# Attention stage of a two-layer kernel: the row norm on ScalarE, block scales by another VectorE form, and four VectorE steps at other places of the order

## What was changed

Five things change in `attention_phase`, and the output stays the same function of the inputs.

1. The normed row `xn = (x - mean) * rstd` is no longer made on VectorE with a subtract and a multiply. ScalarE makes it, as `Identity(x * rstd + shift)`, and GpSimd supplies `shift = -mean * rstd` in one more small instruction behind `rsqrt`, after a wait on its own result (`scale_done`). On ScalarE it stands between `new_values_hi` and the exponential. GpSimd waits in addition until ScalarE has read the pair of `rstd` and `shift` two rows earlier.
2. The block scales of the tiles (L95) are made by `scalar_tensor_tensor` with a tensor `wleast` of 1e-30 (128x16) in place of a second immediate. GpSimd sets `wleast` once, and VectorE and ScalarE wait for it at the stage's start.
3. `gathered` and `moments` of an odd batch b (for row b + 3) stand within `project_lo`: the two sums after step 1, the moments after step 4.
4. `tile_rounded(b+1)` of an odd batch stands after step 6 of `project_lo`, and `tile_blocks(b+2)` after step 7, its last.
5. `moments` waits until `rstd` and `shift` of two rows earlier are done.

The diff, with declarations cut:

```diff
+def mx_scales_by(dve, st, src, amax, scale, inv, least):
+
+    st.did(dve.tensor_reduce(amax, blocks(src), axis=AX.X, op=ALU.max, apply_absolute_value=True))
+    st.settle()
+    st.did(dve.scalar_tensor_tensor(out=scale, in0=amax, scalar=1.0 / FP8_MAX, in1=least, op0=ALU.mult, op1=ALU.max))
     st.settle()
     st.did(dve.reciprocal(inv, scale))
     st.settle()
...
+                pool.memset(wleast[:, :], MX_EPS).then_inc(const_set, 1)
+                pool.wait_ge(const_set, 6)
 
                 def norm(n):
                     k = n % 2
                     pool.wait_ge(stat_done, n + 1)
                     apart(pool)
-                    rsqrt(pool, st, rstd[:, k:k + 1], mv[:, k, 1:2], power[:, :], rstd_done)
+                    if n >= 2:
+                        pool.wait_ge(xn_done, n - 1)
+                        apart(pool)
+                    rsqrt(pool, st, rstd[:, k:k + 1], mv[:, k, 1:2], power[:, :], scale_done)
+                    pool.wait_ge(scale_done, n + 1)
+                    pool.tensor_scalar(shift[:, k:k + 1], mv[:, k, 0:1], rstd[:, k:k + 1], -1.0,
+                                       ALU.mult, ALU.mult).then_inc(rstd_done, 1)
...
+                def norm(n):
+                    k = n % 2
+                    act.wait_ge(rstd_done, n + 1)
+                    if n >= 1:
+                        act.wait_ge(x_ps, n)
+                    act.activation(xn[:, :], row_of(n), ACT.Identity, scale=rstd[:, k:k + 1],
+                                   bias=shift[:, k:k + 1]).then_inc(xn_done, 1)
+                act.wait_ge(const_set, 6)
                 values_hi(0)
                 for n in range(NB):
+                    norm(n)
                     rows_hi(n)
...
                     new_values_hi(b)
+                    if b + NB < B:
+                        norm(b + NB)
                     act.wait_ge(nmax_done, b + 1)
...
                 def moments(n):
                     k = n % 2
+                    if n >= 2:
+                        dve.wait_ge(rstd_done, n - 1)
                     st.did(dve.bn_stats(stats[:, k, :], row_of(n)))
                     st.settle(alone=True)
                     dve.bn_aggr(mv[:, k, :], stats[:, k, :]).then_inc(stat_done, 1)
-
-                def norm(n):
-                    k = n % 2
-                    dve.wait_ge(rstd_done, n + 1)
-                    dve.wait_ge(stat_done, n + 1)
-                    if n >= 1:
-                        dve.wait_ge(x_ps, n)
-                    dve.tensor_scalar(xn[:, :], row_of(n), mv[:, k, 0:1], rstd[:, k:k + 1],
-                                      ALU.subtract, ALU.mult).then_inc(xn_done, 1)
...
-                    mx_scales(dve, st, wsrc[n % 3][:, :], wamax[:, :], wscale[n % 2][:, :], winv[:, :])
+                    mx_scales_by(dve, st, wsrc[n % 3][:, :], wamax[:, :], wscale[n % 2][:, :], winv[:, :],
+                                 wleast[:, :])
...
                         dve.tensor_tensor(w[:, LO, q % DC, :], bank[4 + q % 4][:, 0:NB * S],
                                           w[:, HI, q % DC, :], ALU.subtract).then_inc(qk_lo, 1)
+                        if q == 1 and t >= 1:
+                            if_row(gathered, t * NB - 1 + AHEAD)
+                        if q == 4 and t >= 1:
+                            if_row(moments, t * NB - 1 + AHEAD)
+                        if q == 6 and t >= 1:
+                            tile_rounded(t * NB)
+                        if q == 7 and t >= 1:
+                            tile_blocks(t * NB + 1)
...
                     new_values_lo(b)
-                    if b + NB < B:
-                        norm(b + NB)
                     inverse(b)
...
                         add(b - 1)
-                    if i == NB - 1 and t + 1 < GR:
-                        project_lo(t + 1)
-                    if b + AHEAD < B:
-                        gathered(b + AHEAD)
-                        moments(b + AHEAD)
-                    if b + 1 < B:
+                    if i == NB - 1:
+                        if t + 1 < GR:
+                            project_lo(t + 1)
+                    else:
+                        if_row(gathered, b + AHEAD)
+                        if_row(moments, b + AHEAD)
                         tile_rounded(b + 1)
-                    if b + 2 < B:
-                        tile_blocks(b + 2)
+                        if b + 2 < B:
+                            tile_blocks(b + 2)
```

More of the change, by code:

```diff
@@ L95, in mx_scales @@
     st.did(dve.tensor_scalar(scale, amax, 1.0 / FP8_MAX, MX_EPS, ALU.mult, ALU.max))
+    st.settle()
+    st.did(dve.reciprocal(inv, scale))
+    st.settle()
+def mx_scales_by(dve, st, src, amax, scale, inv, least):
+    st.did(dve.tensor_reduce(amax, blocks(src), axis=AX.X, op=ALU.max, apply_absolute_value=True))
+    st.settle()
+    st.did(dve.scalar_tensor_tensor(out=scale, in0=amax, scalar=1.0 / FP8_MAX, in1=least, op0=ALU.mult, op1=ALU.max))
     st.settle()
@@ L1350, in attention_phase @@
         wscale = [sb(f"awscale{n}", [P, D // MXB]) for n in range(2)]
-        wamax, winv = sb("awamax", [P, D // MXB]), sb("awinv", [P, D // MXB])
+        wamax, winv, wleast = (sb(f"aw{n}", [P, D // MXB]) for n in ("amax", "inv", "least"))
+        shift = sb("ashift", [S, 2])
         crow_in, x3_out, got = ([sem(f"{n}{k}") for k in range(2)] for n in ("crow_in", "x3_out", "got"))
@@ L1357, in attention_phase @@
         stat_done, rstd_done, xn_done = sem("astat_done"), sem("arstd_done"), sem("axn_done")
+        scale_done = sem("ascale_done")
         x_ps, xg_hi, xg_lo = sem("x_ps"), sem("xg_hi"), sem("xg_lo")
@@ L1464, in _ @@
                 pool.memset(prob[:, KEYS:], 0.0).then_inc(const_set, 1)
-                pool.wait_ge(const_set, 5)
+                pool.memset(wleast[:, :], MX_EPS).then_inc(const_set, 1)
+                pool.wait_ge(const_set, 6)
                 def norm(n):
@@ L1561, in tile_hi @@
                                    ).then_inc(w_hi, 1)
-                act.wait_ge(const_set, 5)
+                def norm(n):
[6 more added lines that the diff above has]
+                act.wait_ge(const_set, 6)
                 values_hi(0)
                 for n in range(NB):
+                    norm(n)
                     rows_hi(n)
@@ L1662, in tile_lo, with if_row @@
                                       w[:, HI, :, at * P:at * P + P], ALU.subtract).then_inc(w_lo, 1)
+                def if_row(work, n):
+                    if n < B:
+                        work(n)
                 def project_lo(t):
@@ L1693, in add @@
                                              in1=row, op0=ALU.mult, op1=ALU.add).then_inc(x3_done, 1)
+                dve.wait_ge(const_set, 6)
                 tile_blocks(0)
@@ L1702, in _ @@
                     moments(n)
-                    if n >= 1:
-                        norm(n - 1)
                     if n >= 2:
```

## What the kernel has to compute

```python
x = x + tanh(g_xattn[0]) * L0_xattn(layernorm(x), ctx, ...)      # a decayed sum over ctx
x = x + tanh(g_ffn[0])   * L0_ffn(layernorm(x), ...)             # 16 experts, top 2, and a shared one
x = x + tanh(g_xattn[1]) * L1_xattn(layernorm(x), ctx, ctx, wq, wk, wv, wo)
x = x + tanh(g_ffn[1])   * L1_ffn(layernorm(x), gate_w, up_w, down_w)
```

```python
q, k_new, v_new = xn @ wq.T, xn @ wk.T, xn @ wv.T
k, v = concat(ctx, k_new), concat(ctx, v_new)                    # 461 keys for a batch
attn = softmax(q @ k.T * 512 ** -0.5)
out = (attn @ v) @ wo.T
```

```python
scales = max(max_abs / 448, 1e-30)                               # one for each 32 elements
q = (blocks / scales).astype(float8_e4m3fn)
w = q * scales
```

## The kernel as it stood

| what | value |
|---|---|
| median of the runs | 2240.69 us (2239.47 to 2241.76, 3 runs) |
| the profiled execution, own time | 2237.67 us |
| its span | 2235.8 us |
| granted clock of TensorE over the span | 0.942 of full speed |
| TensorE busy | 1924.2 us, 86% |
| VectorE busy | 1517.3 us, 68% |
| ScalarE busy | 586.8 us, 26% |
| GpSimd busy | 831.8 us, 37% |
| first and last projection of the attention loop after the first one | 886.57 us and 1384.93 us from the span's start |

### Its profile

One profiled execution on the slowest core, in us unless ns is written; L12 is line 12 of the kernel. 1 busy time (PEld: TensorE's weight loads), 2 busy tenths in 40 slices (PEclk: granted clock), 3 DMA queues, 4 the chain that ended last, 5 costly groups with the idle time before them and its releaser, 6 DMA issues. The chain is left out here.

```text
span 2235.8 us, 36387 instructions
## 1 busy us (share of the span) xinstructions
PE 1924.2 (86%) x12995; PEld 1167.9 (52%) x13071; DVE 1517.3 (68%) x2603; ACT 586.8 (26%) x1149; POOL 831.8 (37%) x665
## 2 busy tenths in 40 slices
PE   3527899989699947898888889599999999999998
PEld 1214555455577735676777767344444444444443
DVE  1176677652588855878787787377777777777774
ACT  0121221221466633333333333111111111111110
POOL 0154424430232344546455554133333333333332
PEclk8757999999899978999999999899999999999999
DMA  9573412210888857656565654233233233322322
GB/s 316 187 246 95 142 48 99 98 49 24 270 271 278 276 154 145 149 139 151 135 164 130 163 139 84 78 87 74 66 72 69 63 69 70 70 66 61 70 62 51
DMA packets 360950, 278.29 MB, mean 124 GB/s; under 512 B 249414, under 2 KB 278086, under 8 KB 360592
## 3 DMA queue, kind: packets, MB, share of 16 engines
q1 hardware_dynamic: 350704, 255.40, 42.8%
q0 software_dynamic: 10144, 21.53, 3.4%
HBM read 164.32 MB, written 60.34 MB: 100 GB/s over the span
## 5 line engine op out<-in xcount | busy, mean ns | idle before, releaser
L2138 PE MATMUL bank<-gateT,xqT 128*128 128x512 bf16 x1150 | 266.6, 381 | 26.9 <-DMA xqT<-mxb 20.8
L2138 PE MATMUL bank<-upT,xqT 128*128 128x512 bf16 x1200 | 275.3, 379 | 0.0
L2152 PE MATMUL bank<-downT,mhT 128*128 128x512 bf16 x1200 | 269.1, 381 | 6.6 <-DMA mhT<-hb 6.6
L2138 PEld LDWEIGHTS bank<-gateT,xqT 128*128 128x128 bf16 x1200 | 117.5, 98 | 167.9 <-DMA xqT<-mxb 20.9
L2019 POOL TENSOR_TENSOR hq<-hr,hscale 128x1024 f32<-128x1024 f32 x50 | 95.6, 1913 | 292.7 <-DVE hr L2100 292.7
L2152 PEld LDWEIGHTS bank<-downT,mhT 128*128 128x128 bf16 x1200 | 117.9, 98 | 150.0 <-DMA mhT<-hb 7.1
L2138 PEld LDWEIGHTS bank<-upT,xqT 128*128 128x128 bf16 x1200 | 117.4, 98 | 141.6
L2090 DVE TENSOR_TENSOR hraw<-mact,bank 128x512 f32<-128x512 f32 x100 | 68.3, 683 | 128.3 <-ACT mact L2053 128.3
L1841 PE MATMUL bank<-wT,oT 128*100 128x512 bf16 x384 | 97.7, 409 | 57.8 <-issue 55.2
L2053 ACT ACTIVATE mact<-bank 128x512 f32<-128x512 f32 x100 | 59.3, 593 | 320.9 <-PE bank L2138 320.9
L1280 PE MATMUL bank<-xsT,gu 128*128 128x256 bf16 (+1 forms) x1152 | 130.1, 275 | 14.8 <-DVE gu L1195 14.0
(11 more groups left out here) (246 smaller groups left out, 3607.2 us busy)
## 6 DMA issues: line engine op xcount, KB each, us to landing
crow<-in_ctx SPq DMA_DIRECT2D x32, 512.0 KB, 6.8
arow<-in_ctx SPq DMA_DIRECT2D x32, 512.0 KB, 5.6
gu_raw<-in_L_ffn_w_gate SPq DMA_DIRECT2D x16, 704.0 KB
gu_raw<-in_L_ffn_w_up SPq DMA_DIRECT2D x16, 704.0 KB
slots_d<-zeros SPq DMA_DIRECT2D x4, 2048.0 KB, 13.7
xs<-slots_d SPq DMA_DIRECT2D x16, 512.0 KB, 4.8
down_raw<-in_L_ffn_w_down SPq DMA_DIRECT2D x16, 512.0 KB
eout_d<-eo SPq DMA_DIRECT2D x32, 256.0 KB, 2.1
```

Of the source, the lines that this page charges most:

```text
L2138: ins = pe.matmul(bank[2 * u + v][:, :], xqT[k][:, a, c, :], w[:, h, c, i0:i0 + D], start=n == 0, stop=n == 11)
L2152: ins = pe.matmul(bank[6 + k][:, :].rearrange("p (r q) -> p r q", r=4), hT[j][:, a, c, :], downT[:, h, 2 * j + c // 4:16:4, c % 4, :], sta ...
```

## A guess before measuring

TensorE was taken to bound the projection and VectorE's list the rest. A pair of 31.64 us, 3.96 off the mean, gave 55.4 us over fourteen pairs, plus 1.4 at the ends: 56.8 off, 2184 us, range 2165 to 2208.

## On the chip

New time over old: 0.967, so faster.

The changed kernel takes 2167.14 us (2163.56 to 2168.17, 4 runs) against 2240.08 us beside it: a ratio of 0.967, 95% interval 0.965 to 0.969, so 73 us less. The forecast was 2184 with a range of 2165 to 2208: the direction and the range held, the gain was 16 us larger than the likeliest case.

The account below looks back on a forecast made before the run.

Parts of the forecast that it names:

- What bounds the kernel: Attention loop: TensorE limits the projection (8.4 us), VectorE's list the other 27, until TensorE's 30.9 us a pair are the limit.
- The moved work costs nothing: Even half: 3.04 us of sums, moments and rounding go into the projection, hidden by VectorE's 5.8 us of waits there.
- Even half: From the projection's start to LO of the probabilities: 16.9 us in place of 20.15, 3.25 us gained a pair.
- Odd half: From LO of the probabilities to the next projection: 14.7 us in place of 15.19, 0.45 us gained a pair.
- Ends of the stage: First pair, prologue and last pair of the attention stage: 0.5, 0.6 and 0.3 us gained, 1.4 in all.
- the rival in which TensorE is the limit: Odd half: L1650 does not meet the second L1477, so the pair is 30.9 us; 2174 us, chance 0.23.
- The rival of scales still locked out: Odd half: L95 shut out through GpSimd's small instructions and L1495, pair about 33.0 us; 2203 us, chance 0.17.
- The one with table switches: ScalarE loads tables around norm and exponential, two switches a batch: 2224 us, or 2256 at 2.1 us each; chance 0.04.
- ScalarE's norm: Behind new_values_hi: about 0.8 us for 512 columns with two pointer operands, costing nothing; turn_rows no longer waits.

Follow-up runs that it names:

- the tuned order: Kernel after with, in the odd half, attended_lo ahead of the scales' reciprocal, largest scores ahead of tile_divided, tile_step's second instruction behind the last add: 2157.11 us.
- the moves alone: Kernel before with only parts 3 and 4: sums, moments, rounding and block maxima of an odd batch within the projection; 2192.07 us, ratio 0.980.
- the slack run: Kernel after with the tile's block maxima taken twice in the odd half, ahead of attended_lo: 2181.83 us, ratio 0.975.
- part 2 alone: Kernel before with only the block scales' new form, by a scalar and a tensor operand: 2236.56 us, ratio 0.999.

## Review

### Why the prediction was right in direction and too small in size

*What bounds the kernel.* Right. Taking work off VectorE's list outside the projection shortened the pair, in the even half until TensorE was the limit, in the odd half to within about 0.5 us of it. The limit itself I put too high: 30.9, the busy time of the earlier trace rows. In the kernel after TensorE is busy for 30.49, in the tuned order for 29.98, with the same matmuls. The last matmuls ahead of a stop are shown for 0.72 us in `score`, where without a stop the next ones start after 0.56. The difference counts as busy, so a busy time taken from a stretch with stops is no floor.

*The moved work costs nothing.* Right: the projection kept its 8.40 us, in the kernel after and with the moves alone.

*Even half.* Forecast 16.9 from the projection to LO of the probabilities, measured 16.60 (1086.38 - 1069.78), so 3.55 us gained where 3.25 were forecast. `attended_lo` at 11.1, measured 11.19. The 0.3 come from TensorE's side. LO of the probabilities (L1763, 1086.38) waits 0.25 us for ScalarE's second copy of them, so `tile_step` no longer holds it up. `output` started at 12.78 and not at 12.95, for 1151.00 less the idle time still held a modelled end; `turn_prob` came at 15.37 instead of 15.55, and the probabilities at 16.5 instead of 16.8. `tile_step` had to be earlier too, and was (16.35 for 16.9): GpSimd's copies ended at 15.6, where 16.1 was forecast.

*Odd half.* Here a term was mis-sized. Forecast 14.7 (0.45 gained), measured 13.91 (1.28 gained). The scales at 0.17 (I took 0.3) and L1664 at 1.27 (1.3 to 1.4) were right. The term that failed is the stretch from the first instruction of `tile_step` to LO of the probabilities: 2.45 forecast, for two lockouts, and 1.75 measured (1066.16 to 1067.91), for one. The first copy took 1.15 and not 1.34, as no VectorE instruction held it up, and had just ended. The second instruction did wait, for the second copy. The text named this alignment as its weakest step. The gap on GpSimd ahead of `scale_tile` was also smaller than the 0.65 us forecast, 0.35 in the odd half, and was enough. That time of VectorE's list passes on to the pair whole is shown by the slack run (1.18 us net put in, 1.2 longer), and that less would not have helped beyond 0.14 us by the run with `tile_step`'s second instruction later. The mis-sized term makes 0.7 of the 1.13 us by which the pair was off (31.64 forecast, 30.51 measured), the even half 0.3. The 1.13 us are 15.8 over fourteen pairs.

*Ends of the stage.* Forecast 1.4 us, measured none: the first of the fourteen projections starts at 886.67 in place of 886.57, and from the last projection's start to the last `output` it is 31.36 us in both kernels.

*The rivals.* What came is nearest to the rival in which TensorE is the limit (0.23): one lockout in `tile_step`, not two. But it was the first instruction that went free, not the second as the rival had it, and in the odd half VectorE stayed the limit. Its 2174 lies nearer the result than the forecast's 2184, but partly by luck, as its floor was too high. The rival of scales still locked out rests on a true mechanism: the form is no help, as the run with part 2 alone shows with 1.38 us. That agrees with the Trainium skill (GPSIMD Engine Reference, Specifications), which names VectorE instructions with two SBUF inputs as ones that contend with GpSimd. The rival did not come about, as the shift on GpSimd and the wait ahead of it let the scales go first; the run in which the shift stands one place later brings it back (1.39). The one with table switches did not come: there is one load of 1283 ns in the stage. That agrees with the Trainium skill (ScalarE: Activation LUTs, Table sets: the hidden batching unit), which has identity in every set. That rival also has a slip in its sum: with four switches a pair, 2.1 us each make the pair 34.5 + 4 x 0.82 = 37.8, not 36.7, and the time some 2271, not 2256.

*ScalarE's norm.* 807 ns against about 0.8 forecast, without a stop before `turn_rows`.

### What to carry to other kernels

Read idle time before instructions on the engine that should be the limit, find the instruction that ends it, and look for work ahead of that instruction which can go where its engine waits anyway. When an instruction takes many times what its size asks, compare its end with the ends on GpSimd: what it costs is then a matter of when it starts, and one small instruction on the other engine, or another place in the order, settles it. The other form tried here, with two SBUF inputs, did not. And take a floor for TensorE from matmuls that run without stops, and compare start to start, as a stop of 0.1 or 0.2 us is not shown as idle time.

### What the hardware showed beyond that

A VectorE instruction with two SBUF inputs is not sure to get in when GpSimd's instruction under way ends. In the earlier trace rows L1641 did, 0.35 us after its start; in the run with the shift behind, L1671 was passed over at two such ends and took 3.29 us, in all odd halves alike. In both cases GpSimd's next instruction followed without a gap, so the gap alone does not tell them apart. What decides which engine goes first stays open. In that run it cost 2.6 us a time (3.29 for 0.68), with a dense row of instructions on GpSimd.
